# Output product tile by tile with resident weight blocks, a third of the outer weight blocks turned on TensorE, and edge writes in groups of four

### What does this kernel compute?

```python
h = layernorm(x)
q, k, v = h @ wq.T + bq, h @ wk.T + bk, h @ wv.T + bv               # "outer" products
q2, k2, v2 = q @ wiq.T + biq, k @ wik.T + bik, v @ wiv.T + biv      # "inner" products, 16 heads of 64
mask = full((384, 384), -inf).at[src, dst].set(w[edge_type - 1])    # 6144 edges, the last of equal ones wins
attn = softmax(q2 @ k2.T / 8 + mask)                                # per head
x = x + (attn @ v2) @ wo.T + bo                                     # "output" product
h2 = layernorm(x)
logits = h2 @ gate_w.T                                              # two of four experts are picked for a token
x = x + sum_e cw[:, e] * ((silu(h2 @ w1[e]) * (h2 @ w3[e])) @ w2[e])
```

### Which lines change?

- Outer weight blocks: every third is turned by TensorE (eight float32 transposes) instead of by a transposing DMA; splits run up to three units ahead instead of two.
- Edge keys: TensorE multiplies float16 end points with a selection matrix instead of turning a float32 copy made by GpSimd; the 12 comparisons are spread over three rounds of units instead of two, and each compares a batch with the later batches of its group of four. A group's four indirect writes then wait only for the group before, where each write had waited for the one before it.
- Output product: tokens by dims, 128 columns to a matmul. Six of eight weight blocks get rooms of their own in the spent `q`, `k`, `v` projections, two the old buffers. The splits of blocks 3 to 7 move into the attention steps of round 8. The bias is added to `x` by GpSimd beforehand. The rows of tile 0 are complete first, then those of 1 and 2, and layer norm, turns, logits and the first expert product follow tile by tile. The turns of the output and 26 filler transposes (`KEEP_UP`) are gone.

The core of the diff:

```diff
+def on_pe(it, k, outer):
+    return outer and (k % 3 == 2 or (isinstance(it, int) and it == 0 and k < 2))
...
-keys_per_unit = [[0, 2, 1, 1, 1, 1], [1, 1, 1, 1, 1, 1]]
+    return k // 3 - (7 if k % 3 == 2 else 0)
+keys_per_unit = [[0, 1, 1, 0, 1, 1], [0, 1, 1, 0, 1, 1], [0, 1, 1, 0, 1, 1]]
...
+wo_room = [flat_block(proj["q"][0]), flat_block(proj["q"][1]), wbt[0][:], wbt[1][:],
+           flat_block(proj["k"][0]), flat_block(proj["k"][1]),
+           flat_block(proj["v"][0]), flat_block(proj["v"][1])]
+wo_free = [U_OUT - 2, U_OUT - 2, U_OUT - 2, U_OUT - 1, U_OUT - 1, U_OUT - 1, U_OUT, U_OUT]
+sum_bank = [[bank[2], bank[5]], [bank[3], bank[7]], [bank[4], bank[2]]]
...
+    def wo_turn(b):
+        sp.wait_ge(w_lo, U_OUT + b + 1)
+        sp.wait_ge(mm_done, wo_free[b])
+        sp.dma_start_transpose(wo_room[b].rearrange("p h k c -> p (h k) c"),
+                               wn[b % 3].rearrange("p h d -> p (h d)")).then_inc(w_landed[b % 3], 16)
...
+    def write_group(c, s):
+        pool.wait_ge(places_ready, 2 * s + c + 1)
+        pool.wait_ge(mask_written[c], 16 * (4 * s + 1))
         for j in range(4):
-            for c in range(2):
-                write_batch(c, 4 * group_of[n + c] + j)
+            b = 4 * group_of[2 * s + c] + j
+            pool.indirect_dma_start(mask_dram[c], bass.IndirectOffsetOnAxis(ap=place[:, b:b + 1], axis=0),
+                                    val[:, b:b + 1], None).then_inc(mask_written[c], 16)
+    for s in range(GROUPS // 2):
+        for c in range(2):
+            write_group(c, s)
     for c, dst in enumerate((negmask[:], over)):
...
     for t in range(T):
-        rstd_of(t, norm2_step, KD * T + 2 * (t + 1))
+        pool.tensor_tensor(x[:, t, :], x[:, t, :], same[:], ALU.add).then_inc(bo_added, 1)
...
-            mm = pe.transpose(score_bank[n % 2][:, P * j:P * (j + 1)], keyb[:, 4 * group_of[n] + j, :], ident[:])
+            b = 4 * group_of[n] + j
+            mm = pe.matmul(score_bank[n % 2][:, P * j:P * (j + 1)], ends_mul[:, b:b + 1].to_broadcast([2 * NB, P]),
+                           ends16[:], start=True, stop=True)
...
+    def weight_turns(it, k):
+        pe.wait_ge(raw_in[k], 16 * it + 16)
+        if not (isinstance(it, int) and it == 0 and k == 0):
+            pe.wait_ge(w_lo, k if isinstance(it, int) and it == 0 and k < 3 else 6 * it + (k - 2))
         for half in range(2):
             for j in range(4):
-                k = 4 * half + j
-                mm = pe.transpose(bank[half][:, P * j:P * (j + 1)], raw[u][:, P * k:P * (k + 1)], ident[:])
+                kk = 4 * half + j
+                mm = pe.transpose(bank[half][:, P * j:P * (j + 1)], raw[k][:, P * kk:P * (kk + 1)], ident[:])
             mm.then_inc(w_turned, 1)
...
+    def turn_ahead(it, k):
+        if k % 3 == 0:
+            weight_turns(it, k + 2)
     def outer_unit(it, k):
...
+    def wo_part(t, blocks, ks, done=False):
+        for b in blocks:
+            dst = sum_bank[t][b // 4][:, P * (b % 4):P * (b % 4 + 1)]
+            for k in ks:
+                for ai, wi in ((0, 0), (0, 1), (1, 0)):
+                    mm = pe.matmul(dst, ot[ai][:, k, P * t:P * (t + 1)], wo_room[b][:, wi, k, :],
+                                   start=(b % 4 == 0 and k == 0 and ai == 0 and wi == 0),
+                                   stop=(b % 4 == 3 and k == KD - 1 and ai == 1))
+        if done:
+            mm.then_inc(out_sum, 1)
...
     for k in range(6):
+        if k == 0:
+            for b in range(3):
+                block_ready(b)
         if k == 4:
             output_turn(8, 0)
-        early(0, [k])
-        early(1, [k])
+        for t in range(2):
+            wo_part(t, range(3), [k])
         att_step(8, 1, k, True, True, False)
-    w_ready(8, 2)
+    block_ready(3)
+    for t in range(2):
+        wo_part(t, [3], range(6))
+    att_step(9, 0, 0, False, True, False)
     pe.wait_ge(masked_max, 6 * KD - 1)
-    early(2, [0, 1])
-    att_step(9, 0, 0, False, True, False)
-    early(2, [2, 3])
+    wo_part(2, range(2), range(6))
...
-    def out_turn(r):
-        c = C_OUT + r
-        pe.wait_ge(y_ready, U_INNER + r + 1)
-        pe.wait_ge(t3_split, c - 1)
-        turn3(t3_bank[r % 2], lambda j: ybuf[r % 2][:, P * j:P * (j + 1)])
...
-            out_turn(r - 1)
-        product(acc, wb[u % 3], ot, range(3 if r >= 3 else 6, KD), True)
+    wo_part(0, range(4), [KD - 1], True)
+    wo_part(0, range(4, KD), [KD - 1], True)
+    wo_part(1, range(4), [KD - 1], True)
+    pe.wait_ge(att_ready, 6 * KD)
+    wo_part(1, range(4, KD), range(KD), True)
     pe.wait_ge(gate_in, 16)
...
-        mm = pe.transpose(acc_bank[1][:, NE * k:NE * (k + 1)], gate_n[:, P * k:P * (k + 1)], ident[0:NE, 0:NE])
+        mm = pe.transpose(bank[5][:, NE * k:NE * (k + 1)], gate_n[:, P * k:P * (k + 1)], ident[0:NE, 0:NE])
     mm.then_inc(gate_turned, 1)
-    out_turn(KD - 1)
...
-    pe.wait_ge(gate_split, 1)
-    pe.wait_ge(f_lo, 1)
-    for t in range(T):
+    layer_norm_turns(C_LN2, 0)
+    wo_part(2, range(4), [KD - 1], True)
+    wo_part(2, range(4, KD), range(KD), True)
...
+        if t == T - 1:
+            mm.then_inc(f_used, 1)
+    layer_norm_turns(C_LN2, 1)
+    pe.wait_ge(gate_split, 1)
+    logits_of(0)
+    pe.wait_ge(f_lo, 1)
+    first_up(0)
+    layer_norm_turns(C_LN2, 2)
+    logits_of(1)
+    first_up(1)
+    logits_of(2)
...
+    def w_ahead(it, k, outer=False):
+        last = isinstance(it, int) and it == 3
+        if outer and k % 3 == 0 and not (isinstance(it, int) and 6 * it + k == 0):
+            w_part(it, k + 2, True)
+        if not outer or k % 3 != 2 or (last and k == 5):
+            w_part(it if k < 3 else it + 1, (k + 3) % 6, outer and not (last and k >= 3))
...
-    for r in range(3, KD):
-        w_part((U_OUT + r) // 6, (U_OUT + r) % 6)
...
     def compare_keys(n):
         dve.wait_ge(keys_turned, n + 1)
-        if n >= 2:
-            dve.wait_ge(keys_compared, n - 1)
+        if n >= 1:
+            dve.wait_ge(keys_compared, n)
+        at = 0
         for j in range(4):
-            b = 4 * group_of[n] + j
-            ins = dve.scalar_tensor_tensor(out=same[:, P * (4 * (n % 2) + j):P * (4 * (n % 2) + j + 1)], in0=score_bank[n % 2][:, P * j:P * (j + 1)],
-                                           scalar=edge[:, 3, b:b + 1], in1=upper[:], op0=ALU.is_equal,
-                                           op1=ALU.mult, accum_out=later[:, b:b + 1])
+            b, width = 4 * group_of[n] + j, P * (4 - j)
+            ins = dve.scalar_tensor_tensor(out=same16[:, at:at + width], in0=score_bank[n % 2][:, P * j:4 * P],
+                                           scalar=edge[:, 3, b:b + 1], in1=later_than[:, 0:width],
+                                           op0=ALU.is_equal, op1=ALU.mult, accum_out=later[:, b:b + 1])
...
         if k == 4:
             output_part(8, 1)
         att_step(8, 1, k, True, True, False)
+        if k in wo_split_at:
+            u = U_OUT + wo_split_at[k]
+            w_part(u // 6, u % 6)
...
+    def out_result(t, half):
+        dve.wait_ge(out_sum, 2 * t + half + 1)
+        part = x[:, t, 512 * half:512 * (half + 1)]
+        dve.scalar_tensor_tensor(out=part, in0=sum_bank[t][half][:], scalar=W_BACK, in1=part,
+                                 op0=ALU.mult, op1=ALU.add).then_inc(out_added, 1)
+        dve.wait_ge(out_added, 2 * t + half + 1)
+        dve.bn_stats(stats[:, t, half, :], part).then_inc(norm2_step, 1)
...
-    dve.wait_ge(norm2_step, KD * T)
-    for t in range(T):
...
-    for t in range(T):
-        normed(2, t)
+    dve.wait_ge(bo_added, T)
+    out_result(0, 0)
+    out_result(0, 1)
+    var_of2(0)
+    out_result(1, 0)
+    normed(2, 0)
+    out_result(1, 1)
+    var_of2(1)
```

More of the change, by code:

```diff
@@ L201, in gnn_moe_kernel @@
         tok_f = sb("tok_f", [P, NE * ST])
[L202 removed]
+        mask_dram = [nc.dram_tensor(f"edge_mask{c}", [N * N + 4 * P, 1], F32).ap() for c in range(2)]
         mask_rows = [m[0:N * N, :].rearrange("(t p n) o -> p t (n o)", t=T, p=P) for m in mask_dram]
@@ L244, in gnn_moe_kernel @@
         mm_done = sem("mm_done")
+        bo_in = sem("bo_in")
+        bo_added = sem("bo_added")
+        out_sum = sem("out_sum")
+        out_added = sem("out_added")
         y_ready = sem("y_ready")
@@ L441, in _ @@
                         load(k, (wo, k), 0)
-            for k in range(2):
-                turn(8, k)
-                load(k, (wo, 6 + k), 0)
+            def wo_turn(b):
[3 more added lines that the diff above has]
+                                       wn[b % 3].rearrange("p h d -> p (h d)")).then_inc(w_landed[b % 3], 16)
+            for b in range(2):
+                wo_turn(b)
+                load(b, (wo, 6 + b), 0)
             w2_rows = w2.rearrange("e h d -> (e h) d")
@@ L460, in mixed_down @@
                 sp.dma_start(raw[w2_slot[s]][:], w2_rows[row:row + P, :]).then_inc(raw_in[w2_slot[s]], 16)
[L462 to L465, removed]
-                else:
```

(135 more changed lines are left out.)

233 lines of the change are left out of this document (98 added, 135 removed).

### Where does the old version spend its time?

The page is one execution under the profiler, slowest core; times in us unless marked ns, Lnnn a source line. Parts: engine busy times, 40 slices in busy tenths (PEclk is TensorE's granted clock), DMA queues, the critical chain, the costliest instruction groups (busy, mean ns, idle before and its releaser), DMA issues.

```text
span 554.2 us, 11741 instructions
## 1 busy us (share of the span) xinstructions
PE 496.8 (90%) x4272; PEld 362.5 (65%) x4272; DVE 381.0 (69%) x855; ACT 268.5 (48%) x457; POOL 117.2 (21%) x152
## 2 busy tenths in 40 slices
PE   5979898898839999999999799797999999999986
PEld 5845554454527767776776456764888887788862
DVE  5797784554426777777767654798876676766777
ACT  3523333333517777776775311233555554554651
POOL 4453454344421100111010000142001010000550
PEclk8889999999969999999999789999999999999998
DMA  8499999999977779777776394619789879878933
GB/s 293 176 234 229 228 208 233 228 223 227 226 199 176 187 176 183 187 182 166 181 183 113 78 217 86 192 48 294 217 229 282 242 207 304 269 205 224 298 147 114
DMA packets 181743, 112.10 MB, mean 202 GB/s; under 512 B 125436, under 2 KB 166596, under 8 KB 181704
## 3 DMA queue, kind: packets, MB, share of 16 engines
q1 hardware_dynamic: 175200, 97.01, 71.2%
q0 software_dynamic: 5280, 11.70, 6.9%
q10 hardware_dynamic: 1224, 2.87, 1.4%
HBM read 74.57 MB, written 7.10 MB: 147 GB/s over the span
## 4 chain that ended last, share of the span: by engine, by line
PE 39%; DMA 24%; DVE 16%; issue 10%; ACT 7%; POOL 1%; ACTq 1%; DVEq 1%; POOLq 0%
DMA edge_mask<-val,place 20%; PE bank L1059 12%; PE bank L718 10%; PE bank L1073 7%; DMA w<-xn 3%; DVE xn L1488 2%; PE bank L830 2%; ACT xn L1173 2%; PE bank L694 2%; DVE w L1727 1%; DMA etw<-_L_gnn_edge_type_weights 1%; DVE pt L1482 1%; ACT w L1307 1%; PE bank L848 1%; ACT y L1254 1%
## 5 line engine op out<-in xcount | busy, mean ns | idle before, releaser
L718 PE MATMUL bank<-xt_hi,w 128*128 128x384 f16 (+1 forms) x416 | 98.7, 317 | 13.6 <-DMA w<-xn 10.5
L1059 PE MATMUL bank<-xn,w 128*128 128x224 f16 x800 | 95.3, 259 | 1.8 <-DVE kt_hi L1941 1.2
L1059 PEld LDWEIGHTS bank<-xn,w 128*128 128x128 f16 x800 | 76.6, 98 | 3.6 <-DVE kt_hi L1941 2.1
L1488 DVE SCALAR_TENSOR_TENSOR xn<-raw,xn 128x1024 f16<-128x1024 f32 x53 | 64.9, 1227 | 10.3 <-ACT xn L1173 10.0
L1307 ACT ACTIVATE w<-raw 128x1024 f16<-128x1024 f32 x45 | 47.1, 1053 | 45.8 <-PE bank L1059 26.1
L1727 DVE SCALAR_TENSOR_TENSOR w<-raw,w 128x1024 f16<-128x1024 f32 x45 | 56.1, 1249 | 17.0 <-ACT w L1307 16.7
L718 PEld LDWEIGHTS bank<-xt_hi,w 128*128 128x128 f16 x416 | 40.0, 99 | 41.7 <-issue 6.9
L622 POOL DMA_INDIRECT edge_mask<-val,place x48 | 50.9, 1061 | 67.1 <-DMA edge_mask<-val,place 60.2
L718 PE MATMUL bank<-xt_lo,w 128*128 128x384 f16 (+1 forms) x208 | 64.8, 317 | 0.0
L1173 ACT ACTIVATE xn<-raw 128x1024 f16<-128x1024 f32 x53 | 55.5, 1051 | 9.5 <-DMA w<-xn 9.5
L1231 ACT ACTIVATE probs<-masked,negmax 128x384 f32<-128x384 f32 x48 | 29.5, 614 | 31.3 <-DVE negmax L1627 29.9
(11 more groups left out here) (263 smaller groups left out, 971.9 us busy)
## 6 DMA issues: line engine op xcount, KB each, us to landing
raw<-in_L_ffn_w SPq DMA_DIRECT2D x62, 512.0 KB, 4.7
raw<-in_L_gnn_wq SPq DMA_DIRECT2D x8, 512.0 KB, 5.0
raw<-in_L_gnn_wk SPq DMA_DIRECT2D x8, 512.0 KB, 4.6
raw<-in_L_gnn_wv SPq DMA_DIRECT2D x8, 512.0 KB, 4.4
raw<-in_L_gnn_wiq SPq DMA_DIRECT2D x8, 512.0 KB, 4.6
raw<-in_L_gnn_wik SPq DMA_DIRECT2D x8, 512.0 KB, 4.3
raw<-in_L_gnn_wiv SPq DMA_DIRECT2D x8, 512.0 KB, 4.3
raw<-in_L_gnn_wo SPq DMA_DIRECT2D x8, 512.0 KB, 4.1
```

Source lines behind the costliest of these rows:

```text
L718: mm = pe.matmul(acc, w[wi][:, k, :], act[ai][:, k, :], start=(k == 0 and wi == 0 and ai == 0), stop=(k == KD - 1 and wi == 1))
L1059: mm = pe.matmul(bank[which][:, 0:CAP], w[wi][:, k, :], xe[ai][:, k, :], start=(k == 0 and wi == 0 and ai == 0), stop=(k == KD - 1 and wi ...
L1488: dve.scalar_tensor_tensor(out=nat[:, 1, :], in0=raw[k][:], scalar=W_SCALE, in1=nat[:, 0, :], op0=ALU.mult, op1=ALU.subtract).then_inc(w_l ...
```

### What were the times without the change?

| what | before |
|---|---|
| median of 3 runs | 557.38 us |
| the profiled execution's own time | 555.92 us |
| its span in the profile | 554.2 us |
| TensorE (PE) busy | 496.8 us, 90% |
| VectorE (DVE) busy | 381.0 us, 69% |
| ScalarE (ACT) busy | 268.5 us, 48% |
| GpSimd (POOL) busy | 117.2 us, 21% |
| share of the DMA engines taken by queue q1 | 71.2% |

### What was expected?

TensorE was taken to set the outer units' pace up to about 150 us, with waits for DMAs and a small copy; the output stage was the large term. 557.4 - 7 - 7 - 18 = 525 us, 8 chances in 10 between 512 and 540 us.

### Did it help?

New time over old: 0.9524, so faster.

The changed kernel takes 529.92 us (median of 4 runs, 529.01 to 534.23) against 557.13 us before (4 runs, 554.71 to 558.92): ratio 0.9524, 95% interval 0.9469 to 0.958, faster by 27.2 us. A second comparison, made later with the same changed kernel, gave 530.33 us against 561.92 us, ratio 0.9479 (0.9407 to 0.9552). Three of the 13 executions of the kernel before in that comparison were in a slower state; the median of the other ten is 560.24 us, 29.9 us above the changed kernel.

The account below looks back on a forecast made before the run.

Parts of the forecast that it names:

- The output stage: Output product through logits and first expert product: would end near 342 us against 360 us, a gain of 18 us.
- the terms of the first part: Outer units and the wait behind them: 7 us from grouped edge writes, net 7 us from turned blocks and key turns.
- Grouping the edge writes removes most of the 9.1 us wait: Before the first softmax: edge writes in groups of four finish early, so TensorE's wait for a small copy mostly goes; 7 us.
- Turned blocks and cheap key products: Outer rounds: most of 10.8 us of transposing-DMA waits goes, against seven more blocks for TensorE to turn; net gain 7 us.
- about 4 us: Attention steps before the output product: expected stretch from the splits of blocks 3 to 7, VectorE paying 1.23 us for each.
- near 313 us: Expected time of the attention's end, after which some 360 matmuls of 128 columns of the output product are left.
- 20 predicted: Output product left after the attention: some 360 matmuls of 128 columns at 0.054 us each, 20 us, ending near 333 us.
- 9 predicted: After the output product: only the last tile's norm, turns, logits and first expert product follow, about 9 us, to 342 us.
- 360 us: Old kernel's end of logits with the first expert product, near 359.6 us at the earliest, set against 342 us after.
- What comes after is unchanged: Everything behind the logits and first expert product: no gain or loss counted.
- The strongest way to the other side: Attention-step splits wait for transposing DMAs, holding softmax 5 us a block; with stalled outer units 562 us; slower by over 0.5%: 0.03.

### Why was the prediction right, and where its terms were off?

The prediction was 525 us, within 512 to 540 us; measured were 529.9 us, 27.2 us less than before. The direction, the three places of the gain and the range held. The output stage gave half of its term, two terms were missing (3.6 us gained at the start, 2.3 us lost behind the logits), and the terms of the first part were right as a sum between the profiles but depend on each other. That the total came within 5 us of the forecast is in part luck: the sum was 32 us, and the 9 us that the output stage fell short were partly made up by the early start, which the prediction did not have.

**The main cause.** Most of the gain comes from waits that TensorE no longer has in the first part of the kernel. Before, TensorE waited there 10.8 us for weight blocks from transposing DMAs and 9.1 us for a small copy queued behind 48 edge writes that went one by one on each of two masks. The change turns every third outer block on TensorE and lets four edge writes go together. With both undone and all else of the change kept, the kernel took 558.3 us against 530.3 us, 27.9 us more, where the kernel before was 29.9 us above the changed one in the same comparison (560.2 us). With only the output stage put back it took 537.0 us: that stage is worth 6.7 us. The two figures add up to more than the whole gain, as the kernel with both undone is slower in its first part than the kernel before was. Between the profiles 15.4 of 25.7 us were gained between the first product and the output stage, where these two parts work, and 9.0 us in the output stage.

**"Grouping the edge writes removes most of the 9.1 us wait: 7 us."** Right: the last write goes out at 109.4 us instead of 149.8 us, and the wait for the copy shrank to about 2 us. But its worth depends on what else is done: with the old manner of writing put back the kernel took 548.2 us, 17.9 us more, and TensorE waited 19.2 us. The quicker outer units would have run into the old chain of writes.

The Trainium skill, "DMA: Bandwidth & Descriptors", section "Two DMAs through the same engine are not ordered", says that the completion semaphore is the ordering that a kernel has between two DMAs, and that the same queue is no substitute for it. That is why the old writes had to wait for each other, with later edges overwriting earlier ones; the change can drop the wait inside a group because the comparison now finds equal keys across its four batches. That equal keys would come out in the wrong order without the wait was tried in no run. What the wait cost the traces show: 2.4 us a write with it, 1.27 us from issue to issue for most writes inside a group without it.

**"Turned blocks and cheap key products: net 7 us."** Somewhat too small. With these 7 turns given back to transposing DMAs the kernel took 551.7 us in the median (540.2 us in its quickest of ten executions), 21.4 or 9.9 us more, and in an execution of 550.2 us TensorE waited 19.6 us for weight blocks. With the edge writes in the old manner in both kernels, giving the turns back cost 10.0 us (548.2 to 558.3 us), so about 10 us is the firmer size. The prediction priced only the waits that it saw. Without the turned blocks TensorE's waits for transposing DMAs are longer than they were before, with the DMA engines busy to a share of 1.09 from 60 to 95 us against 0.89 with them; that this load is the whole cause is not shown, since those runs keep an order of splits made for the turned blocks. What the cheap key products gave alone was not measured.

The two terms together were put at 14 us, and the profiles show 15.4 us between the first product and the output stage. A further 3.6 us are an earlier first product (19.14 to 15.58 us) that the sum did not have: ScalarE's first split no longer stands behind the edge type weights, which landed at 10.02 us.

**"The output stage: 18 us."** Half of it came: from the transposing DMA that releases the attention steps of round 8 to the end of the logits 71.6 us became 62.6 us, 9.0 us less, and putting the old stage back cost 6.7 us. The step that failed is the stretch of the attention steps by "about 4 us" and the start of the remaining product "near 313 us", right after the attention and 25.8 us after that DMA. The attention ended 32.2 us after it, a stretch of 10.4 us. TensorE worked at the product until the last block landed and waited only 0.4 us for it, so the stretch is what cost the time. A step with a split took 3.48 us instead of 1.89 us, because ScalarE does the split (0.95 us on the chain) between two exponentials and VectorE its half (1.23 us) between two reductions; five splits make some 8 of the 10.4 us. The last block landed 35.1 us after that DMA, 9.3 us later than the predicted start of the remaining product. With the five splits moved behind the steps, the steps took 1.92 us again, but the kernel 542.4 us: the splits must be early, and they cost where they are. The rest of the estimate held: from there the product ran for 19.9 us (20 predicted), with 324 matmuls of 128 columns where 360 were counted, and norm, turns and logits of the last tile took 7.5 us (9 predicted, with the first expert product). The "360 us" for the old end was also high: the last logits ended at 358.74 us.

**"What comes after is unchanged."** The experts are; the stretch between the logits and their main loop is 2.3 us longer. In the first profile TensorE waits there 2.6 us and 2.0 us where it had one wait of 2.1 us; in the second the waits are 2.5 us and 0.5 us. What lengthens the stretch was not tried and stays open.

**The strongest way to the other side** had the splits wait for transposing DMAs and hold the softmax by 5 us a block, 562 us. A split held a step by 1.6 us, so this did not happen.

**A reading that fell.** In the first profile of the changed kernel TensorE waits 6.3 us for a block whose transposing DMA took 13.71 us beside the read-back of the masks, which looked like a gain lost to a collision. With the read-back cut to an eighth the kernel took 529.2 us, only 1.2 us less and within the spread of the executions. In a second profile the same wait is 2.8 us.

### What carries over to other kernels?

When two chains meet at one wait, the wait in the profile is only the difference of their lengths: shortening the later one alone gains at most that difference, and shortening the earlier one alone only lengthens the wait. Here the wait was 9.1 us before, and 19.2 us with the quicker outer units and the old edge writes; once both chains were shorter, undoing the edge writes cost 17.9 us. Work that goes into a latency-bound loop of small steps costs its time on each engine of the chain even where those engines are half idle; count it per step, and weigh it against how early its result is needed. Before a single long landing in a profile becomes an explanation, look at a second execution.

### What did the runs show of the hardware?

- The same two read-backs of 576 KB took 13.2 and 12.5 us in one execution and 5.2 and 5.7 us in another of the same kernel. The Trainium skill, "DMA: Bandwidth & Descriptors", section "Issuing engines are not separate DMA queues", says that DMAs of all engines interleave on the same 16 DMA engines; the traces agree: the transposing DMA issued by SyncE beside these read-backs of GpSimd's queue landed after 13.71 and 10.28 us, where the median of the same kernel's from 20 to 60 us is 5.6 us, and with the read-backs cut to 72 KB those from 105 to 125 us land after 7.4 us at most.
- A weight block of 512 KB (two float16 halves) by transposing DMA landed after 4.3 us in the median from 160 to 260 us, before and after the change, about 122 GB/s (524288 bytes / 4.3 us), while other DMAs ran. From 20 to 60 us of the kernel before, where the DMA engines were busy to a share of 0.90 instead of 0.76, the median was 5.8 us. Eight float32 transposes of TensorE for the same block took 0.88 us on the chain.
- The granted clock fell after TensorE had stood. With the splits behind the attention steps TensorE waited 7.5 us up to 295.20 us, and up to 299.20 us it then had a granted clock of 0.50, the lower of its two levels (1.2 and 2.4 GHz). It waited 5.8 us again up to 314.35 us and had 0.50 up to 318 us; the 216 matmuls that began there had 0.82 in the mean and took 14.81 us. The changed kernel waited 0.4 us at that place, and the same matmuls ran at 1.00 and took 12.22 us. That is 2.6 us of the 12.1 us that this run lost.
- With the indirect writes going to the two masks in turn, each waiting for the one before on its own mask, a write went out every 2.4 us. With the same waits, but four writes to one mask and then four to the other, it was every 3.6 us, and TensorE's wait for what follows them grew from 19.2 to 53.4 us.
